# Causal attention on eight cores: chunks visited in the order 1, 2, 4, 3, rows of maxima copied by ScalarE, and scores that begin on the free row half

## The chip, the cores and the metric

The kernel runs on all 8 NeuronCores of one Trainium2 chip. Two cores share one of the four batches, and each returns half of its rows. The metric is the device time in microseconds of the slowest core. Nothing is exchanged between cores; core pairs differ only in their data.

## The reference, cut to what matters

```python
x = layernorm(L0_attn_x)                 # (4, 2048, 256), H = 16 heads, d = 16
q, k = split(x @ W_attn); v = heads(x)
scores = einsum('bhtd,bhsd->bhts', q, k) / sqrt(d)
scores = where(causal, scores, -1e9)
y = softmax(scores) @ v                  # the attention stage of the kernel
e = v[1:] - y[:-1]                       # error of each step
k2 = heads(x[:-1] @ W_k2)
qa = -leaky_relu(-q[1:] * scale, 0.02);  ka = sigmoid(0.02 * k2 * scale)
y2 = tril(qa @ ka.T) @ e                 # linear attention over the errors
out = L0_attn_x + (y + y2) @ W_proj + ffn(x)
# ffn: sigmoid(xr @ W_r) * (relu(xk @ W_k)**2 @ W_v), xr and xk mixed with the row before
```

## The kernel before, in words

Each core handles 2048 rows of one batch (the first core of a pair has its rows padded in front and hidden) and returns the last 1024. There are three stages, each a block of five engine programs: project (layer norm, q, k, k2, the feed-forward part), attention, and mix (linear attention, output projection). Only attention is changed.

**Cells and blocks.** The queries are cut into four chunks of 512 (`CH`), the 16 heads into four groups of four (`QH`). A pair of a chunk and a group is a cell; `cells` lists the 16 cells, chunk by chunk. In the texts chunks and groups count from 1, so cell (4,3) is chunk index 3 and group index 2 in the code. A cell of chunk c has 4c blocks (`blocks`), one for each 128 keys up to the causal edge. In the last four blocks of a cell, the diagonal ones, only 512, 384, 256 and 128 queries are left and a mask is added.

**Two passes for every cell.** The softmax needs each query's maximum first. In the first pass TensorE multiplies 128 queries of a head by up to 512 keys into one of three PSUM banks (`slot`, `SLOTS = 3`), line L1159, and VectorE takes the row maxima from it: L1347 where no mask is needed, L1342 with the mask. Each such step is a "unit" of the list `peaks`. A chunk 3 cell has 42 units and a chunk 4 cell 58. After the last unit of a cell `negate` (L1355, L1358, L1361) makes negated maxima in two fp16 parts, three units later TensorE turns them to rows ("turn", L1171) in a slot, and VectorE copies the rows to `mrow` (`keep_rows`, L1371). SP then stores them with four DMAs (`rows`, L1114) in two spare rows of the query tile `qst`, so that the second pass subtracts the maxima inside its matmul.

In the second pass TensorE makes, for each block, the scores of two heads (`scores`, L1187, masks L1194) in each of two PSUM tiles `score[half]`; ScalarE takes exp of each (L1322, 128 partitions x up to 1024 columns); and TensorE multiplies by the values into `acc` (`product`, L1210), one block behind. ScalarE copies `acc` out at the end of the cell (`copy_sums`, L1303).

**Row halves.** A query and key tile holds even heads on partitions 0 to 63 and odd heads on 64 to 127 (`HROWS = 64`). Peaks and scores use 64 rows of the array each, products all 128. `scores` always takes e = 0 first, that is the lower half.

**The order of TensorE's work** is planned when the program is built, by `order()`. The scores of cell g may begin when nine list entries behind its turn are issued (`AFTER_TURN`). The entries from there to the same point of the next cell are spread over the blocks of cell g in proportion to their columns, so the scores of a cell run beside the peaks of the next. `LEAD = 0.3` shifts cell g's starting goal by 0.3 x n/4 of that cell's entries (n the group index), in every chunk but the last visited. In the last cell but one the peaks are done three blocks before its end (`EARLY`); the last cell has no peaks beside it. Its blocks take the early work instead, from the second block on: for each of 8 tiles of 128 earlier rows a turn (L1224), VectorE's division (L1379, L1382), GpSimd's subtraction (L1275) and an addition to the state (L1233), in the slots.

**SP's queue** runs in order: for each cell the rows, and behind the rows of each chunk's second cell (for the first chunk too) the loads of the next chunk, six DMAs of 128 KB for its keys and six for its queries. `qst` has two buffers; before a third or fourth chunk uses one, GpSimd rewrites its spare rows (`hide`). Keys of all four chunks stay in their own tiles.

**Semaphores.** `peak_scored` counts entries scored by TensorE, `peak_read` entries read by VectorE, turns included; the entry w waits until entry w - 3 is read.

Of the kernel before, what the change touches and what calls it, by code (L numbers as in the profile page):

```python
# [21 lines left out]
P = 128  # L22
# [78 lines left out]
class FirstChunk:  # L101
# [4 lines left out]
        "peak_scored", "peak_read", "nmax_done", "scored", "exp_done", "pv_done", "acc_copied", "early_turned",  # L106
# [816 lines left out]
def attention_stage(nc, ap, scr, val, first, start, mix, w_proj, w_loaded):  # L923
# [7 lines left out]
    cells = [(c, n) for c in range(CPB) for n in range(NQ)]  # L931
# [45 lines left out]
    turn_of = {item[1]: w for w, item in enumerate(peaks) if item[0] == "turn"}  # L977

# [67 lines left out]

    with ExitStack() as ctx:
# [29 lines left out]
        nmax_done = steps_of["nmax_done"]  # L1077
        scored = steps_of["scored"]
# [19 lines left out]
        with nc.Block() as block:  # L1098
            @block.sync
            def _(sp):  # L1100
                def load(c):
                    sp.wait_ge(k_cleared[c], 1)
                    load_halves(sp, kst[c], K_HALVES, scr.k, c, k_loaded[c])
                    sp.wait_ge(q_cleared[c], 1 if c < BUFS else SHARE)
                    load_halves(sp, qst[c % BUFS], Q_HALVES, scr.q, c, q_loaded[c])


                def rows(g):
                    c, n = cells[g]
                    sp.wait_ge(peak_read, START + turn_of[g] + 1)  # L1110
                    for e in range(SHARE):
                        for i in range(HALVES):
                            row, head = HROWS * e + SH + i, PAIR * n
                            sp.dma_start(qst[c % BUFS][row:row + 1, head:head + PAIR, :  # L1114
                                                       ].rearrange("o a (i t) -> o (a i) t", t=P),
                                         mrow[g % 2][COLS // SHARE * e:COLS // SHARE * (e + 1), i, :]
                                         ).then_inc(m_loaded[g], 16)

                for g, (c, n) in enumerate(cells):
                    rows(g)  # L1120
                    if g == 1:
                        first.wait_stores(sp)
                        load(1)
                    if g == NQ * OWN_CHUNK + 2:

                        for i in range(2):
                            sp.wait_ge(y_stored[i], 16 * NQ * OWN_CHUNK // 2)
                        for b in range(EARLIER_BUFS - 1):
                            earlier[b].load(sp, EarlierInputs.TILES * b)
                    if g == NQ * (CPB - 1) + 1:  # L1130

                        b = EARLIER_BUFS - 1
                        assert (CPB - 2) % BUFS == 0
                        sp.wait_ge(pv_done, START + first_block[NQ * (CPB - 1)])
                        earlier[b].load(sp, EarlierInputs.TILES * b)
                    if n == 1 and 0 < c < CPB - 1:
                        load(c + 1)
                sp.dma_start(mix.vnext[:, :, :], scr.xn[BEFORE + 1:T + 1, :].rearrange("(i p) c -> p i c", p=P)
                             ).then_inc(mix.vnext_loaded, 16)
                sp.dma_start(w_proj[:, :, :], ap["w_proj"].rearrange("(k p) n -> p k n", p=P)).then_inc(w_loaded, 16)  # L1140
                for s in start.steps.values():
                    sp.sem_inc(s, START)
                for tile in range(EARLIER_BUFS * EarlierInputs.TILES, NE, EarlierInputs.TILES):

                    sp.wait_ge(early_added, START + tile - (EARLIER_BUFS - 1) * EarlierInputs.TILES)
                    earlier_of(tile)[0].load(sp, tile)

            @block.tensor
            def _(pe):
                def peak(w):  # L1150
                    _, g, unit = peaks[w]
                    c, n = cells[g]
                    if w == first_unit[g] and n == 0:
                        pe.wait_ge(q_loaded[c], 16 * LOADS)
                        pe.wait_ge(k_loaded[c], 16 * LOADS)
                    pe.wait_ge(peak_read, START + w - SLOTS + 1)
                    for i, h, seg, at in unit:
                        wd = width(g, i, seg)
                        last = nc.tensor.matmul(slot[w % SLOTS][:, at:at + wd],  # L1159
                                                qst[c % BUFS][rows_of(h), column(n, h), P * i:P * (i + 1)],  # L1160
                                                kst[seg][rows_of(h), column(n, h), 0:wd], start=True, stop=True)
                    last.then_inc(peak_scored, 1)

                def turn(w):
                    g = peaks[w][1]
                    dst = slot[w % SLOTS][:, :].bitcast(FP16)
                    pe.wait_ge(peak_read, START + w - SLOTS + 1)
                    pe.wait_ge(nmax_done, START + (g + 1) * NEGATE)
                    pe.sem_inc(gate, 1)
                    for i in range(HALVES):  # L1170
                        last = nc.tensor.transpose(dst[0:COLS, P * i:P * (i + 1)], npart[:, i, :], ident[:, :])  # L1171
                    last.then_inc(peak_scored, 1)

                def scores(b, half):
# [9 lines left out]
                    for e in range(2):  # L1184
# [3 lines left out]
                                                qst[c % BUFS][rows_of(h), column(n, h), t0:CH],  # L1188
                                                start=True, stop=not diag)
                    if diag:  # L1190
                        for part in range(2):
                            for e in range(2):
# [23 lines left out]
                def early_turn(j):  # L1216
                    x, use, i = earlier_of(j)
                    if j == 0:
                        pe.wait_ge(peak_read, START + len(peaks))
# [30 lines left out]
            def _(pool):  # L1250
# [5 lines left out]
                def hide(c, e):  # L1256
                    assert c + BUFS >= OWN_CHUNK
                    pool.wait_ge(pv_done, START + first_block[NQ * (c + 1)])
                    pool.wait_ge(q_cleared[1], 1)
                    if c:  # L1260
                        pool.wait_ge(q_cleared[c + BUFS - 1], SHARE)
                    if e:
                        pool.wait_ge(q_cleared[c + BUFS], e)
                    rows = slice(HROWS * e + HIDE_FROM, HROWS * (e + 1))
                    nc.gpsimd.tensor_copy(as_pairs(qst[c % BUFS][rows, :, :]),
                                          first.hide_pair[rows, :].bitcast(FP32).to_broadcast(
                                              [HROWS // 2, HP * CH // 2])).then_inc(q_cleared[c + BUFS], 1)
# [11 lines left out]
                for g, (c, n) in enumerate(cells):  # L1279
# [7 lines left out]
                    if n == NQ - 1 and c + BUFS < CPB:  # L1287
                        hide(c, 0)
                    if n == 0 and 0 <= c - 1 < CPB - BUFS:
                        hide(c - 1, 1)  # L1290

            @block.scalar
            def _(act):
# [10 lines left out]

                first.wait_stores(act)
# [6 lines left out]
                for c in range(1, CPB):  # L1312
                    nc.scalar.activation(as_pairs(kst[c][:, :, :]),
                                         first.fill_keys(c).to_broadcast([P, HP * CH // 2]), ACT.Copy
                                         ).then_inc(k_cleared[c], 1)
                for b, (g, j) in enumerate(blocks):
# [3 lines left out]
                    for half in range(2):  # L1320
                        act.wait_ge(scored, START + 2 * b + half + 1)
                        nc.scalar.activation(prob[(2 * b + half) % (2 * PROBS)][:, :, 0:wd], score[half][:, :, 0:wd],  # L1322
                                             ACT.Exp, scale=by).then_inc(exp_done, 1)
                    if g and j == 0:
                        copy_sums(g - 1)
# [3 lines left out]
            def _(dve):  # L1329
# [21 lines left out]
                def negate(g):  # L1351
                    dve.wait_ge(peak_read, START + last_unit[g] + 1)
# [11 lines left out]

                def keep_rows(w):
                    g = peaks[w][1]
                    dve.wait_ge(peak_scored, START + w + 1)
                    if g >= 2:

                        dve.wait_ge(m_loaded[g - 2], ROWS_STORED)  # L1370
                    nc.vector.tensor_copy(mrow[g % 2][:, :, :].rearrange("p s t -> p (s t)"),  # L1371
                                          slot[w % SLOTS][:, :].bitcast(FP16)[0:COLS, 0:HALVES * P]
                                          ).then_inc(peak_read, 1)

# [323 lines left out]
```

## Time and profile before

| | us |
|---|---|
| median of 3 runs | 559.97 (558.23 to 569.4) |
| profiled execution, slowest core | 559.48 |
| its span, first to last instruction (core 2) | 557.8 |
| spans of the eight cores | 552.6 to 557.8 |
| attention, last cell's sums copied | 507.14 to 507.74 |

The page gives busy time of each engine, and the span in 40 slices. A line number names the line of the program that made an instruction. A matmul's duration holds its latency: of two matmuls that follow each other on the same row half, the second starts 0.21 us after the first at 2.4 GHz (512 columns) though each shows 0.39. "PEclk" is the clock that was granted to TensorE as a share of 2.4 GHz: 1.00 is 2.4 and 0.50 is 1.2 GHz.

### The profile page before, as it was taken

The numbers are of one execution on the slowest core, as the hardware profiler recorded it, in microseconds if no ns is written. First come the engines' busy times: TensorE is split into PE (matmuls) and PEld (weight loads), VectorE is DVE, ScalarE is ACT, GpSimd is POOL, SyncE is SP. The second block draws the span as 40 slices with busy tenths as digits, with TensorE's granted clock in tenths as the row PEclk, the third lists the DMA queues.
The fourth block names the chain that finished last, engine by engine and source line by source line (L and its number), as shares of the span: only waits on it lengthen the run. The fifth ranks groups of instructions, "written<-read, shape, count | busy, mean of one in ns | idle before, by whom it ended". The sixth has DMA issues, their size and how long they took to land. (4 is left out here: it accounts for less than half of the span.)

```text
span 557.8 us, 10960 instructions; the slowest of 8 cores (552.6 to 557.8 us)
## 1 busy us (share of the span) xinstructions
PE 494.5 (89%) x4108; PEld 197.9 (35%) x4108; DVE 439.7 (79%) x1165; ACT 326.1 (58%) x412; POOL 51.2 (9%) x106
## 2 busy tenths in 40 slices
PE   0969998797899999899999999999899998997997
PEld 0545766132323233222222132322322222434885
DVE  2477282986989999999999999999999995213674
ACT  1165443444546776677676767688687887783000
POOL 1731000200010100030000000000000000211222
PEclk9979999567969999999999999999999999999999
DMA  8326931144101600000704000000200001402001
GB/s 202 99 76 207 209 114 38 39 64 72 40 16 34 107 19 4 19 21 2 114 2 153 0 2 2 2 1 1 79 0 2 2 1 35 137 1 78 12 20 48
DMA packets 29158, 28.88 MB, mean 52 GB/s; under 512 B 3505, under 2 KB 28338, under 8 KB 29106
## 3 DMA queue, kind: packets, MB, share of 16 engines
q1 hardware_dynamic: 26626, 24.26, 17.9%
q10 hardware_dynamic: 1840, 1.84, 1.1%
q0 software_dynamic: 640, 2.10, 1.0%
q8 instruction: 32, 0.52, 0.4%
q14 instruction: 20, 0.16, 0.1%
HBM read 16.52 MB, written 11.54 MB: 50 GB/s over the span
## 5 line engine op out<-in xcount | busy, mean ns | idle before, releaser
L1322 ACT ACTIVATE prob<-score 128x1024 f32<-128x1024 f32 (+3 forms) x320 | 271.3, 895 | 120.5 <-PE score L1194 69.1
L1347 DVE TENSOR_REDUCE pmax<-slot 128x1 f32<-128x512 f32 x384 | 239.4, 682 | 7.5 <-PE slot L1159 7.1
L1159 PE MATMUL slot<-kst,qst 64*128 64x512 f16 (+3 forms) x640 | 188.6, 368 | 25.3 <-DVE pmax L1342 7.2
L1187 PE MATMUL score<-qst,kst 64*128 64x512 f16 (+3 forms) x640 | 151.5, 356 | 2.4 <-ACT prob L1322 2.1
L1210 PE MATMUL acc<-prob,val 128*17 128x512 f32 (+3 forms) x1280 | 151.9, 547 | 0.2 <-ACT yraw L1303 0.2
L1159 PEld LDWEIGHTS slot<-kst,qst 64*128 64x128 f16 x640 | 50.4, 95 | 207.2 <-DVE pmax L1347 126.0
L1342 DVE CUSTOM_DVE_ANT_0 sums<-slot,mask_qk 128x256 bf16<-128x256 f32 (+3 forms) x256 | 111.0, 485 | 5.2 <-PE slot L1159 2.8
L1187 PEld LDWEIGHTS score<-qst,kst 64*128 64x128 f16 x640 | 38.2, 95 | 22.8 <-ACT prob L1322 11.4
L1194 PE MATMUL score<-mask_kq,pick 64*128 64x64 f16 x512 | 44.5, 196 | 0.0
L1194 PEld LDWEIGHTS score<-mask_kq,pick 64*128 64x128 f16 x512 | 34.8, 99 | 11.5 <-issue 1.6
L1210 PEld LDWEIGHTS acc<-prob,val 128*17 128x17 f32 x1280 | 21.6, 96 | 36.3 <-issue 31.7
L1588 ACT ACTIVATE ysumt<-obank 128x256 f32<-128x256 f32 x8 | 3.1, 384 | 43.1 <-PE obank L1516 43.1
L495 PE MATMUL pbank<-xnt,w_attn 128*128 128x512 f32 x64 | 28.2, 593 | 0.0
L1275 POOL TENSOR_TENSOR early_e<-early_y,earlier 128x256 f32<-128x256 f32 x6 | 4.4, 735 | 236.5 <-DVE early_y L1382 234.7
L1621 DVE TENSOR_TENSOR am<-abank,strict 128x512 f32<-128x512 f32 x32 | 20.4, 683 | 5.1 <-PE abank L1487 5.1
L484 PE MATMUL pbank<-p_ident,xn 128*128 128x128 f32 x32 | 6.0, 349 | 19.9 <-DVE xn L336 14.8
L1342 DVE DVE_READ_ACCUMULATOR2_ANT pmax<- 128x1 f32 x256 | 21.2, 83 | 0.0
L1379 DVE RECIPROCAL early_den<-slot 128x16 f32<-128x16 f32 x8 | 2.1, 258 | 21.0 <-PE slot L1224 21.0
L420 DVE TENSOR_SCALAR kat<-pbank,parity 128x512 f32<-128x512 f32 x4 | 2.8, 747 | 18.7 <-ACT kat L641 18.7
L597 ACT ACTIVATE part<-pbank,halfscale 128x512 f16<-128x512 f32 x16 | 10.7, 686 | 11.8 <-PE pbank L495 11.8
L495 PEld LDWEIGHTS pbank<-xnt,w_attn 128*128 128x128 f32 x64 | 12.4, 194 | 14.5 <-issue 14.2
L1285 POOL DMA_DIRECT2D y_scratch<-yt x8 | 4.6, 571 | 133.0 <-ACT yt L1303 133.0
(156 smaller groups left out, 358.5 us busy)
## 6 DMA issues: line engine op xcount, KB each, us to landing
kst<-k_scratch SPq DMA_DIRECT2D x24, 128.0 KB, 4.2
qst<-q_scratch SPq DMA_DIRECT2D x24, 128.0 KB, 5.9
x_all<-x_in SPq DMA_DIRECT2D x4, 512.0 KB, 9.7
xn_scratch<-xn SPq DMA_DIRECT2D x4, 512.0 KB, 5.3
q_scratch<-part SPq DMA_DIRECT2D x8, 256.0 KB, 3.3
k_scratch<-part SPq DMA_DIRECT2D x8, 256.0 KB, 2.9
y_scratch<-yt POOLq DMA_DIRECT2D x8, 256.0 KB, 2.3
earlier<-y_scratch SPq DMA_DIRECT2D x3, 512.0 KB, 4.9
```

Source lines behind the costliest of these rows:

```text
L484: last = nc.tensor.transpose(bank[k][:, P * j:P * (j + 1)], xn[c % 2][:, j, P * k:P * (k + 1)], ident[:, :])
L495: last = nc.tensor.matmul(bank[2 + m][:, :], w_attn[:, k, P * m:P * (m + 1)], xt[:, k, 1:CH + 1], start=(k == 0), stop=(k == CB - 1))
L597: nc.scalar.activation(part[:, m, 0, :], bank[2 + m][:, :], ACT.Copy, scale=first.halfscale[:, m // CB:m // CB + 1]).then_inc(hi_done, 1)
L1159: last = nc.tensor.matmul(slot[w % SLOTS][:, at:at + wd], qst[c % BUFS][rows_of(h), column(n, h), P * i:P * (i + 1)], kst[seg][rows_of(h), ...
L1187: last = nc.tensor.matmul(score[half][:, e, 0:wd], keys, qst[c % BUFS][rows_of(h), column(n, h), t0:CH], start=True, stop=not diag)
L1194: last = nc.tensor.matmul(score[half][:, e, queries], first.pick[part][rows, :], first.mask_kq[rows, :], start=False, stop=(part == 1))
L1210: last = nc.tensor.matmul(acc[PAD * h:PAD * h + VW, cut(c, j):CH], val[:, j, VW * (QH * n + h):VW * (QH * n + h + 1)], p[:, h % 2, 0:wd], ...
L1285: pool.dma_start(scr.y[n, :, CH * c:CH * (c + 1)], yt[g % 2][:, :]).then_inc(y_stored[g % 2], 16)
L1322: nc.scalar.activation(prob[(2 * b + half) % (2 * PROBS)][:, :, 0:wd], score[half][:, :, 0:wd], ACT.Exp, scale=by).then_inc(exp_done, 1)
L1342: last = nc.vector.tensor_tensor_reduce(out=sums[w % SLOTS][:, at:at + wd], in0=src, in1=mask_qk[:, CH - wd:CH], scale=1.0, scalar=LOWEST, ...
L1347: last = nc.vector.tensor_reduce(dst, src, AX.X, ALU.max)
L1621: nc.vector.tensor_tensor(am[k % 2][:, a, :, :], abank[a][:, :, :], strict[:, :].unsqueeze(1).to_broadcast([P, QH, P]), ALU.mult).then_inc ...
```

## The change

Three things:

1. `ORDER = (0, 1, 3, 2)`: the cells of chunk 4 come before those of chunk 3. Tiles and semaphores of queries go by the place in this order (`visit`), those of keys by the chunk. The load behind the second cell of chunk 2 fetches the keys of chunks 3 and 4 and the queries of chunk 4; the next one only the queries of chunk 3. The lead applies to every chunk but the last visited, which is now chunk 3.
2. `keep_rows` moves from VectorE to ScalarE, with a semaphore `rows_kept` of its own. ScalarE does it behind the exp of the last scores that stand before the turn in TensorE's order. `peak_read` counts units only; TensorE's wait for a slot goes to one semaphore or the other, and SP's rows wait for `rows_kept`.
3. `first_half`: each pair of scores begins on the row half that the last peak before it did not use.

```diff
-    cells = [(c, n) for c in range(CPB) for n in range(NQ)]
+    ORDER = (0, 1, 3, 2)
+    visit = ORDER.index
+    cells = [(c, n) for c in ORDER for n in range(NQ)]
...
-            goal[g] += int(LEAD * n / NQ * (ready[g + 1] - ready[g])) if c + 1 < CPB else 0
+            goal[g] += int(LEAD * n / NQ * (ready[g + 1] - ready[g])) if visit(c) + 1 < CPB else 0
...
+    other_half, first_half = 1, {}
+    for kind, which, half in steps:
+        if kind == "peak" and peaks[which][0] == "unit":
+            other_half = 1 - peaks[which][2][-1][1] % SHARE
+        elif kind == "scores":
+            first_half[which, half] = other_half
+
+    turns_behind, part = {}, -1
+    for kind, which, _ in steps:
+        if kind == "scores":
+            part += 1
+        elif kind == "peak" and peaks[which][0] == "turn":
+            turns_behind.setdefault(part, []).append(which)
...
                 def rows(g):
                     c, n = cells[g]
-                    sp.wait_ge(peak_read, START + turn_of[g] + 1)
+                    sp.wait_ge(rows_kept, START + g + 1)
...
-                    if n == 1 and 0 < c < CPB - 1:
-                        load(c + 1)
+                    if n == 1 and 0 < visit(c) < CPB - 1:
+                        v = visit(c) + 1
+                        for seg in range(max(ORDER[:v]) + 1, ORDER[v] + 1):
+                            load_keys(seg)
+                        load_queries(v)
...
+                def wait_slot(w):
+                    if w < SLOTS:
+                        return
+                    if peaks[w - SLOTS][0] == "turn":
+                        pe.wait_ge(rows_kept, START + peaks[w - SLOTS][1] + 1)
+                    else:
+                        pe.wait_ge(peak_read, START + units_to[w - SLOTS])
...
-                    for e in range(2):
+                    halves = (first_half[b, half], 1 - first_half[b, half])
+                    for e in halves:
                         h = 2 * half + e
...
+                def keep_rows(w):
+                    g = peaks[w][1]
+                    act.wait_ge(peak_scored, START + w + 1)
+                    if g >= 2:
+                        act.wait_ge(m_loaded[g - 2], ROWS_STORED)
+                    nc.scalar.activation(mrow[g % 2][:, :, :].rearrange("p s t -> p (s t)"),
+                                         slot[w % SLOTS][:, :].bitcast(FP16)[0:COLS, 0:HALVES * P], ACT.Copy
+                                         ).then_inc(rows_kept, 1)
...
                         nc.scalar.activation(prob[(2 * b + half) % (2 * PROBS)][:, :, 0:wd], score[half][:, :, 0:wd],
                                              ACT.Exp, scale=by).then_inc(exp_done, 1)
+                        for w in turns_behind.get(2 * b + half, []):
+                            keep_rows(w)
...
                 for w in range(len(peaks)):
-                    if peaks[w][0] == "turn":
-                        keep_rows(w)
-                    else:
+                    if peaks[w][0] == "unit":
                         reduce(w)
```

## Rows read from the trace of the kernel before

**Rows 1.** The page, part 1: busy us, share of the span, weight loads (PEld)
```profile
PE 494.5 (89%) x4108; PEld 197.9 (35%) x4108; DVE 439.7 (79%) x1165; ACT 326.1 (58%) x412; POOL 51.2 (9%) x106
```

**Rows 2.** Busy time by stretch: steady stage, and scores of cell (4,3)
```profile
180.00:460.00 280.00, 262.39 (x2191) 72.33 (x2188) 275.11 (x678) 204.30 (x241) 7.84 (x7) 1.00 0.12 27
439.29:466.82 27.53, 26.54 (x198) 6.22 (x197) 27.17 (x66) 23.76 (x26) 0.00 (x0) 1.00 0.00 1
```

**Rows 3.** VectorE's timeline: start us, us, engine, line; ends of cells' peaks
```profile
207.62 0.19 DVE L1355 TENSOR_REDUCE nmax<-pmax 128x16 f32<-128x32 f32 x1
...
234.72 0.20 DVE L1355 TENSOR_REDUCE nmax<-pmax 128x16 f32<-128x48 f32 x1
...
316.89 0.20 DVE L1355 TENSOR_REDUCE nmax<-pmax 128x16 f32<-128x48 f32 x1
...
354.76 0.22 DVE L1355 TENSOR_REDUCE nmax<-pmax 128x16 f32<-128x64 f32 x1
...
466.82 0.22 DVE L1355 TENSOR_REDUCE nmax<-pmax 128x16 f32<-128x64 f32 x1
```

**Rows 4.** Timeline around copies of the rows, VectorE and SP's DMA issues
```profile
174.59 0.27 DVE L1371 COPY mrow<-slot 16x256 f16<-16x256 f16 x1
...
357.12 0.27 DVE L1371 COPY mrow<-slot 16x256 f16<-16x256 f16 x1
...
357.31 3.18 DVE L1347 TENSOR_REDUCE pmax<-slot 128x1 f32<-128x512 f32 x5
357.41 2.67 SPq L1114 DMA_DIRECT2D qst<-mrow  x4
...
394.74 2.48 DVE L1347 TENSOR_REDUCE pmax<-slot 128x1 f32<-128x512 f32 x4 [0.25 <-PE slot L1159]
```

**Rows 5.** ScalarE: two rows of its timeline, one of its groups by form
```profile
446.59 3.90 ACT L1322 ACTIVATE prob<-score 128x1024 f32<-128x1024 f32 x4 [0.54 <-PE score L1187]
...
497.14 7.20 ACT L1322 ACTIVATE prob<-score 128x1024 f32<-128x1024 f32 x8 [0.23 <-PE score L1187]
...
L1588 ACT ACTIVATE ysumt<-obank 128x256 f32<-128x256 f32 x8 | 3.1, 384 | 43.1 <-PE obank L1516 43.1
```

**Rows 6.** TensorE's timeline, a block with three peaks in cell (4,3)
```profile
461.91 0.39 PE L1159 MATMUL slot<-kst,qst 64*128 64x512 f16 x1
461.91 0.60 PE L1187 MATMUL score<-qst,kst 64*128 64x512 f16 x2
...
463.86 0.39 PE L1159 MATMUL slot<-kst,qst 64*128 64x512 f16 x1
```

**Rows 7.** TensorE's timeline, cells (4,3) and (4,4), and ScalarE's last copy
```profile
467.76 0.34 PE L1187 MATMUL score<-qst,kst 64*128 64x384 f16 x2
...
471.95 0.60 PE L1187 MATMUL score<-qst,kst 64*128 64x512 f16 x4
...
489.36 0.61 PE L1187 MATMUL score<-qst,kst 64*128 64x512 f16 x4
...
490.89 0.66 PE L1224 MATMUL slot<-m_ident,earlier 128*128 128x128 f32 x4
...
491.93 0.61 PE L1187 MATMUL score<-qst,kst 64*128 64x512 f16 x4
...
500.44 0.39 PE L1187 MATMUL score<-qst,kst 64*128 64x512 f16 x2
...
507.14 0.60 ACT L1303 ACTIVATE yraw<-acc 128x512 f32<-128x512 f32 x1 [0.53 <-PE acc L1210]
```

**Rows 8.** Busy time by stretch around a fall of the granted clock
```profile
148.00:152.00 4.00, 3.18 (x27) 1.16 (x25) 4.00 (x11) 2.38 (x4) 0.54 (x1) 1.00 0.00 0
...
152.00:163.00 11.00, 10.23 (x77) 3.44 (x73) 8.33 (x24) 2.81 (x7) 0.00 (x0) 0.53 0.08 27
```

**Rows 9.** The page, part 6: DMA issues, KB each, us from issue to landing
```profile
qst<-q_scratch SPq DMA_DIRECT2D x24, 128.0 KB, 5.9
```

More of the change, by code:

```diff
@@ L977, in attention_stage @@
     turn_of = {item[1]: w for w, item in enumerate(peaks) if item[0] == "turn"}
+    units_to = []
+    for item in peaks:
+        units_to.append((units_to[-1] if units_to else 0) + (item[0] == "unit"))
     def column(n, h):
@@ L1077, in attention_stage @@
         nmax_done = steps_of["nmax_done"]
+        rows_kept = steps_of["rows_kept"]
         scored = steps_of["scored"]
@@ L1100, in _, with load_keys, load_queries @@
             def _(sp):
-                def load(c):
+                def load_keys(c):
                     sp.wait_ge(k_cleared[c], 1)
                     load_halves(sp, kst[c], K_HALVES, scr.k, c, k_loaded[c])
-                    sp.wait_ge(q_cleared[c], 1 if c < BUFS else SHARE)
-                    load_halves(sp, qst[c % BUFS], Q_HALVES, scr.q, c, q_loaded[c])
+                def load_queries(v):
+                    sp.wait_ge(q_cleared[v], 1 if v < BUFS else SHARE)
+                    load_halves(sp, qst[v % BUFS], Q_HALVES, scr.q, ORDER[v], q_loaded[v])
                 def rows(g):
                     c, n = cells[g]
-                    sp.wait_ge(peak_read, START + turn_of[g] + 1)
+                    sp.wait_ge(rows_kept, START + g + 1)
                     for e in range(SHARE):
@@ L1113, in rows @@
                             row, head = HROWS * e + SH + i, PAIR * n
-                            sp.dma_start(qst[c % BUFS][row:row + 1, head:head + PAIR, :
+                            sp.dma_start(qst[visit(c) % BUFS][row:row + 1, head:head + PAIR, :
                                                        ].rearrange("o a (i t) -> o (a i) t", t=P),
@@ L1122, in _ @@
                         first.wait_stores(sp)
-                        load(1)
+                        load_keys(ORDER[1])
+                        load_queries(1)
                     if g == NQ * OWN_CHUNK + 2:
@@ L1153, in peak @@
                     if w == first_unit[g] and n == 0:
-                        pe.wait_ge(q_loaded[c], 16 * LOADS)
-                        pe.wait_ge(k_loaded[c], 16 * LOADS)
-                    pe.wait_ge(peak_read, START + w - SLOTS + 1)
+                        pe.wait_ge(q_loaded[visit(c)], 16 * LOADS)
+                        for seg in range(c + 1):
+                            pe.wait_ge(k_loaded[seg], 16 * LOADS)
+                    wait_slot(w)
                     for i, h, seg, at in unit:
@@ L1191, in scores @@
                         for part in range(2):
-                            for e in range(2):
+                            for e in halves:
                                 rows, queries = rows_of(e), slice(HROWS * part, HROWS * (part + 1))
@@ L1218, in early_turn @@
                     if j == 0:
-                        pe.wait_ge(peak_read, START + len(peaks))
+                        pe.wait_ge(peak_read, START + units_to[-1])
+                        pe.wait_ge(rows_kept, START + NG)
                         pe.wait_ge(start.consts, MixStart.MADE)
@@ L1285, in _ @@
                         pool.dma_start(scr.y[n, :, CH * c:CH * (c + 1)], yt[g % 2][:, :]).then_inc(y_stored[g % 2], 16)
[L1287 to L1290, printed above, removed]
+                    v = visit(c)
+                    if n == NQ - 1 and v + BUFS < CPB:
+                        hide(v, 0)
+                    if n == 0 and 0 <= v - 1 < CPB - BUFS:
+                        hide(v - 1, 1)
             @block.scalar
@@ L1315, in _ @@
                                          ).then_inc(k_cleared[c], 1)
+                for w in turns_behind.get(-1, []):
+                    keep_rows(w)
                 for b, (g, j) in enumerate(blocks):
@@ L1363, in negate @@
                                                    ).then_inc(nmax_done, 1)
[L1365 to L1373, printed above, removed]
                 def early_attention(j):
```

28 lines of the change are left out of this document (14 added, 14 removed).

## The prediction, made before the changed kernel ran

> **What bounds the kernel now.** I read the page first: TensorE is busy 89% of the span and VectorE 79%, so either could be the bound [rows 1]. The stretches decide it. Between 180 and 460 us VectorE is busy 275.1 of 280 us, TensorE 262.4 (its matmuls are pipelined, so that includes their latency) and ScalarE 204.3 [rows 2]. Through this stage VectorE sets the pace: it reduces the peaks (row maxima) that TensorE puts into three slots. Its ends of cell show it: three cells of chunk 3 lie between 234.72 and 316.89, 27.4 us each, three of chunk 4 between 354.76 and 466.82, 37.4 us each [rows 3]. At 466.8 the last peaks are read; from then to the last copy at 507.14 VectorE has nothing to do there and TensorE and ScalarE finish alone [rows 3, 7]. So the attention stage is VectorE's work plus all time in which VectorE waits, and the change is counted in these two. Before and behind it the project and mix stages are untouched.
>
> **The order, at the transition from chunk 4 to chunk 3.** The planner fills the scores of one cell with the peaks of the next. Cell (4,4) has 16 blocks of scores and used to be last; now its scores stand over the peaks of cell (3,1), a chunk 3 cell of 42 units and a turn. The lead constant has put int(0.3 x 3/4 x 43) = 9 of these 43 ahead of it, so 34 are left: VectorE's work is 34/43 x 27.4 = 21.7 us, 21.5 without the rows' copy. The scores need more:
> - 12 full blocks. ScalarE's two exps take 0.97 us each back to back (four in 3.90 us [rows 5]), 1.94 a block. TensorE with three peaks in the block takes 463.86 - 461.91 = 1.95 [rows 6]; here there are 2 or 3. I take 2.0: 24.0 us.
> - 4 diagonal blocks. The last three of cell (4,3), which had no peaks beside them, run from 467.76 to 471.95: 4.2 us [rows 7]; the first I put at 2.2, and some 7.7 peaks at 0.2 us, half of them beside a score on the other row half, add 0.8.
> - ScalarE's copy of the sums and the new copy of the rows, 0.8 us together.
>
> Sum 32.0 us against 21.5: VectorE idles **10.5 us**. Low end: ScalarE alone, 13 x 1.94 + 3.3 for the shorter exps + 0.9 = 29.4, so 8. High end: cell (4,3)'s 27.5 us for 13 blocks, 2.1 each [rows 2], plus 4.2, its boundaries and late peaks, 34, so 12.5.
>
> **The order, at the end.** Now 12 blocks of chunk 3 are left instead of 16. The early work (a turn and an addition for each of 8 tiles, one tile a block from the second block on) stays, and makes blocks TensorE-bound: scores and product 490.89 - 489.36 = 1.53, turn and addition 491.93 - 490.89 = 1.04, 2.57 us a block [rows 7]. Before, the ninth block's scores start at 491.93 and the sums are copied at 507.14: 15.2 us. Now the ninth block is diagonal. The four diagonal blocks took 507.14 - 500.44 = 6.7 us; they now carry what early work is left, one turn and two additions, 1.04 and half of it again, 1.6: 8.3. The end comes **6.9 us** sooner (6 to 8.5, as far as the additions fit in waits). The tail of the cell before it, three diagonal blocks, is the same. Elsewhere the order moves peaks between cells without a gap: cell (2,4) now takes 46 entries (34 before), the first three cells of chunk 4 60 to 63 (59), of chunk 3 43 in 12 blocks (46), all paced by VectorE as before.
>
> **The keys.** The load behind cell (2,2) now brings two chunks of keys: 18 DMAs of 128 KB instead of 12, six more issues on SP's queue ahead of the queries. One of that size lands 5.9 us after its issue at the median [rows 9]. They start at about 175, after that cell's rows, and chunk 4's first peak is wanted after 207.6 [rows 3, 4]: cost nothing. The cover is 20 us; without it each microsecond of delay would be one of VectorE's. The next load has only queries left.
>
> **The copy of the rows.** On VectorE one copy shows 0.27 us, but the next reduction starts 0.19 later (357.12 to 357.31) [rows 4]: 0.2 us each. At some turns VectorE waits right after the copy anyway (0.25 at 394.74 [rows 4]), and in the first cells TensorE at half clock is the late one; so I count 12 of 16: **2.4 us** (0 to 3.5). ScalarE gets 16 copies of 256 columns from PSUM. A 128x256 one took 0.384 us [rows 5]; it uses Copy, which runs among the exps already. Behind it are queued the next exps, and for those wait the scores two halves on and the product. ScalarE is free 27% of 180 to 460 [rows 2]: nothing there, and in the 32.0 us above it is counted. The new waits: TensorE's third peak after a turn now waits for ScalarE, which may still have up to an exp and a half (1.5 us) ahead of the copy; meanwhile VectorE has the two other slots, 2 x 0.62 us, and what it had queued. SP issues the rows' DMAs (2.67 us in all [rows 4]) up to a microsecond later or earlier than now; scores of the cell start nine peaks, 5.6 us, behind the turn. Cost nothing, with 1 us a turn as the upper bound.
>
> The Trainium skill speaks against this move: ScalarE: Activation LUTs, "Rules for kernel authors", sends plain arithmetic to VectorE, and budgets some 0.3 us and 0.83 ns an element for an ACTIVATE. By it a copy would be an estimated 0.51 us and the total 0.1 longer; the 128x256 row has 0.384 and decides.
>
> **The free row half.** Two matmuls on different row halves do run together: at 461.91 a peak and a score start at the same time, and the next starts 0.21 later [rows 6]. Before, scores always begin on half 0; of 320 pairs, 147 follow a peak on half 0 and are turned round. But what counts is how long the whole run takes between two products. For halves 0 | 0 1 | 1 the turned order 0 | 1 0 | 1 takes two passes of 0.21 instead of three; when the next peak is on half 0 or a third peak follows, the lost half is filled later and nothing is won. And where VectorE sets the pace the win is a wait. Bounds: 0, and all of VectorE's idle time in the steady stage, 4.9 us [rows 2]. I take **0.5**, nearer to 0, since TensorE is the bound in few blocks.
>
> **Sum** against the profiled execution (559.5 us; its span 557.8, the median of runs 560.0): 559.5 + 10.5 - 6.9 - 2.4 - 0.5 = **560.2 us**. The order by itself loses some 3.6, the copy wins most of it back.
>
> **The rivals.**
> - *The clock falls in cell (2,4), slower.* Its 46 entries in 8 blocks (7, 6, 6, 6, 8, 6, 4, 3) leave TensorE waiting more than any long cell before. In cell (1,4), with 8, 6, 4, 3 entries, TensorE was at 2.4 GHz with VectorE busy 4.00 of 4 us and itself 3.18; then it fell to 1.2 GHz, and over 152 to 163 VectorE was busy only 8.33 of 11 us [rows 8], a quarter lost, 2.7 us. One such stretch gives 563; all 28.7 us of the cell at that rate, 28.7 / 0.757 - 28.7 = 9.2 us, 569.4. It passes the median from the first microseconds. Against it: all but the first of these blocks have a full product of 1.05 us. Chance 0.2. The Trainium skill has this rule too (TensorE: Matmul & The Clock Gate, "What's actually happening": throttled is the default and activity releases it).
> - *The gap fills, faster.* The scores of (4,4) run at ScalarE's floor (-2.6), the end wins 8 instead of 6.9 (-1.1) and the free half takes half of VectorE's 4.9 us of waits (-2): 554.5. For it: eight exps ran in 7.20 us without a gap [rows 5]. Against: with peaks between, ScalarE waited 0.54 before every four. Chance 0.2.
> - *ScalarE holds the slot.* If the copy comes behind one and a half exps and TensorE, stuck at the slot, holds up a product too, 1 us at each of 12 turns: 572. Chance 0.05.
> - *The turned pairs do nothing at all*: 560.7, inside the forecast.
>
> **How the numbers follow.** Forecast (556 to 564) 0.53, clock 0.2, gap fills 0.2, slot 0.05, else 0.02. The range reaches to the clock rival's far end and below the faster rival: 551 to 569.5. 2% is about what can be told from no change, 549 and 571: faster 0.06 (beyond the faster rival's own sum), same 0.86, slower 0.08 (the slot, and the clock with the high end of the gap).
>
> **What would show it.** VectorE: 9 to 11 us idle in the scores of cell (4,4), at about 371 to 403 us of the span; the copy gone from its line. Attention's last cell about 26 us instead of 33. ScalarE: 16 copies of 0.38 us. No wait on rows kept of over 0.5 us by TensorE. The granted clock at 1.00 in cell (2,4). I am wrong if (4,4)'s scores take under 29 or over 34 us, if a load of keys is waited for, or if VectorE loses time at the turns.

## Result: 1.0% slower, and the profile after

The changed kernel took 565.8 us at the median (563.9 to 566.6, 4 runs), the kernel before 560.1; the ratio is 1.0102 (95% interval 1.0068 to 1.0136). The forecast was 560.2 us, no change that can be told, with a range up to 569.5. A few executions of either kernel, such as the one of 569.4 us before, ran slower on a whole die; no ratio counts them.

The page of the changed kernel, its busy times and the granted clock in 40 slices of 14.1 us, and the clock's line of the kernel before (slices of 13.9 us):

```profile
span 563.7 us, 10965 instructions; the slowest of 8 cores (557.1 to 563.7 us)
...
PE 497.8 (88%) x4108; PEld 198.2 (35%) x4108; DVE 438.7 (78%) x1149; ACT 331.1 (59%) x428; POOL 52.1 (9%) x106
...
PEclk9979999578779999689999999999999999999999
```
```profile
PEclk9979999567969999999999999999999999999999
```

Against [rows 1] VectorE lost 1.0 us of work and ScalarE gained 5.0. New is the dip of the clock in slices 17 and 18. ScalarE's copies of the sums mark the cells; these end cells (2,3), (2,4), (4,1), (4,2), (4,3), (4,4), (3,3) and (3,4) on the slowest core (one copy each, start us first):

```profile
224.56 0.60 ACT L1340 ACTIVATE yt<-acc 128x512 f32<-128x512 f32 x1 [0.43 <-PE acc L1245]
256.59 0.60 ACT L1340 ACTIVATE yt<-acc 128x512 f32<-128x512 f32 x1 [0.27 <-PE acc L1245]
296.75 0.60 ACT L1340 ACTIVATE yraw<-acc 128x512 f32<-128x512 f32 x1
337.19 0.60 ACT L1340 ACTIVATE yraw<-acc 128x512 f32<-128x512 f32 x1
375.41 0.61 ACT L1340 ACTIVATE yraw<-acc 128x512 f32<-128x512 f32 x1
406.42 0.60 ACT L1340 ACTIVATE yraw<-acc 128x512 f32<-128x512 f32 x1
...
487.70 0.60 ACT L1340 ACTIVATE yraw<-acc 128x512 f32<-128x512 f32 x1
513.03 0.60 ACT L1340 ACTIVATE yraw<-acc 128x512 f32<-128x512 f32 x1 [0.53 <-PE acc L1245]
```

Busy time by stretch (us; PE, PEld, DVE, ACT, POOL, then the granted clock, the DMA share and GB/s): cell (4,4), the last cell (3,4), and cell (2,4) of that core.

```profile
375.41:406.42 31.01, 30.57 (x263) 7.51 (x263) 22.20 (x50) 28.74 (x35) 0.00 (x0) 1.00 0.01 2
487.70:513.03 25.33, 24.81 (x234) 11.25 (x234) 5.94 (x18) 19.31 (x25) 5.85 (x8) 1.00 0.23 75
224.56:256.59 32.03, 28.25 (x180) 7.20 (x180) 27.75 (x64) 14.57 (x18) 0.54 (x1) 0.79 0.03 9
```

VectorE idles 31.01 - 22.20 = 8.8 us in cell (4,4), and in the last cell 25.33 us go by where it was 32.9. Cell (2,4) took 32.0 us at a granted clock of 0.79, with VectorE idle for 4.3 of them. On core 1 the clock stayed up, and the same cell took 28.4 (copies at 222.46 and 250.86), with VectorE idle for 0.8 us:

```profile
222.00:251.00 29.00, 23.95 (x190) 6.94 (x189) 28.17 (x65) 14.76 (x20) 0.54 (x1) 1.00 0.03 10
```

The eight cores show 28.4 once and 30.1 to 32.0 seven times for this cell; at full clock all other cells from (2,2) on agree between cores within 0.2 us. So one can read each cell of each run. Lengths of cells in the one profiled execution of each kernel, us, on the cores without a fall in the cell (the last column is the length of (2,4) over all eight cores; the names of the runs are explained with the experiments):

| kernel | (4,1) | (4,2) | (4,3) | (4,4) | (3,1) | (3,2) | (3,3) | (3,4) | (2,4), all cores |
|---|---|---|---|---|---|---|---|---|---|
| before | 37.5 | 37.4 | 35.0 | 32.9 | 29.4 | 29.6 | 31.6 | 29.5 | 21.4 to 22.6 |
| changed | 40.2 | 40.4 | 38.2 | 31.0 | 27.7 | 27.7 | 25.9 | 25.3 | 28.4 to 32.0 |
| order only | 40.0 | 40.4 | 38.2 | 31.0 | 27.7 | 27.7 | 25.9 | 25.3 | 29.7 to 30.8 |
| halves back | 40.2 | 40.4 | 38.2 | 31.0 | 27.7 | 27.7 | 25.9 | 25.3 | 30.1 to 32.0 |
| order back | 37.5 | 37.4 | 35.1 | 32.9 | 29.4 | 29.6 | 31.6 | 29.5 | 21.3 to 22.4 |
| product first, old order | 37.0 | 36.9 | 35.1 | 32.9 | 29.4 | 29.0 | 31.6 | 29.5 | 21.3 to 22.4 |
| copy twice, old order | 37.5 | 37.4 | 35.2 | 32.9 | 29.4 | 29.6 | 31.6 | 29.6 | 21.6 |
| no lead in chunk 4 | 37.9 | 37.4 | 37.4 | 32.1 | 27.7 | 27.7 | 25.9 | 25.3 | 29.0 to 30.6 |
| no lead, chunk 2 even | 37.5 | 37.4 | 37.4 | 32.1 | 27.7 | 27.7 | 25.9 | 25.3 | 23.4 to 24.6 |
| product first | 37.0 | 36.9 | 36.9 | 32.1 | 27.2 | 27.2 | 25.9 | 25.3 | 23.4 to 24.6 |
| product first, copy back | 37.2 | 37.1 | 37.1 | 32.1 | 27.4 | 27.4 | 25.8 | 25.3 | 23.4 to 24.5 |

### The profile page after: what moved, and what is told of

Its sections match the earlier page's. It is cut to its first block and busy times, and to the rows that moved or that the text cites. A ratio compares the mean times of both kernels' runs of the same rounds, so it can differ in the third digit from the quotient of the medians.

```text
span 563.7 us, 10965 instructions; the slowest of 8 cores (557.1 to 563.7 us)
## 1 busy us (share of the span) xinstructions
PE 497.8 (88%) x4108; PEld 198.2 (35%) x4108; DVE 438.7 (78%) x1149; ACT 331.1 (59%) x428; POOL 52.1 (9%) x106
## 5 line engine op out<-in xcount | busy, mean ns | idle before, releaser
L1193 PE MATMUL slot<-kst,qst 64*128 64x512 f16 (+3 forms) x640 | 192.0, 374 | 25.8 <-DVE pmax L1392 9.0
L1245 PE MATMUL acc<-prob,val 128*17 128x512 f32 (+3 forms) x1280 | 154.5, 554 | 0.2 <-ACT yraw L1340 0.2
L1222 PEld LDWEIGHTS score<-qst,kst 64*128 64x128 f16 x640 | 38.2, 95 | 32.2 <-ACT prob L1370 21.9
L1392 DVE DVE_READ_ACCUMULATOR2_ANT pmax<- 128x1 f32 x256 | 21.3, 83 | 0.0
L597 ACT ACTIVATE part<-pbank,halfscale 128x512 f16<-128x512 f32 x16 | 10.5, 685 | 11.6 <-PE pbank L495 11.6
L495 PEld LDWEIGHTS pbank<-xnt,w_attn 128*128 128x128 f32 x64 | 12.1, 190 | 14.2 <-issue 13.7
## 6 DMA issues: line engine op xcount, KB each, us to landing
x_all<-x_in SPq DMA_DIRECT2D x4, 512.0 KB, 12.9
```

What stands on the lines that cost most here:

```text
L495: last = nc.tensor.matmul(bank[2 + m][:, :], w_attn[:, k, P * m:P * (m + 1)], xt[:, k, 1:CH + 1], start=(k == 0), stop=(k == CB - 1))
L597: nc.scalar.activation(part[:, m, 0, :], bank[2 + m][:, :], ACT.Copy, scale=first.halfscale[:, m // CB:m // CB + 1]).then_inc(hi_done, 1)
L1193: last = nc.tensor.matmul(slot[w % SLOTS][:, at:at + wd], qst[visit(c) % BUFS][rows_of(h), column(n, h), P * i:P * (i + 1)], kst[seg][rows ...
L1222: last = nc.tensor.matmul(score[half][:, e, 0:wd], keys, qst[visit(c) % BUFS][rows_of(h), column(n, h), t0:CH], start=True, stop=not diag)
L1245: last = nc.tensor.matmul(acc[PAD * h:PAD * h + VW, cut(c, j):CH], val[:, j, VW * (QH * n + h):VW * (QH * n + h + 1)], p[:, h % 2, 0:wd], ...
L1392: last = nc.vector.tensor_tensor_reduce(out=sums[w % SLOTS][:, at:at + wd], in0=src, in1=mask_qk[:, CH - wd:CH], scale=1.0, scalar=LOWEST, ...
```

## The experiments

All ratios are to the kernel before on the same chip, with 95% intervals.

**The three parts by themselves.** Each edit is to the changed kernel. Order only (code is cut; the semaphores stay those of the changed kernel):

```diff
-                    halves = (first_half[b, half], 1 - first_half[b, half])
+                    halves = (0, 1)
...
-                        for w in turns_behind.get(2 * b + half, []):
-                            keep_rows(w)
...
+                    nc.vector.tensor_copy(mrow[...], slot[w % SLOTS][...]).then_inc(rows_kept, 1)
```

> Only the order of the chunks is changed; the copy of the rows is VectorE's again and scores begin on half 0. Main theory (the terms of the prediction hold, and what was missed is the granted clock in cell (2,4)): the gap and the shorter end give +1.7 us by the stages read from the changed kernel (cell (4,4) 31.0 us of scores against 21.7 of VectorE's work, last cell 25.3 against 32.9), the clock some +3, so 564 to 567, with falls of the clock in cell (2,4) on most cores. Rival A (ScalarE's copy holds slots and costs time): the order alone is cheaper than the whole change, 562 or less. Rival B (the turned row halves cost time): the same direction, and the run with only the halves undone shows it too.

Measured: 1.0098 (1.0059 to 1.0137), like the whole change. The loss is the order's. Rival A asked for 562 us or less, a ratio of 1.0035, below the interval; rival B is looked at with the halves alone.

Copy back on VectorE (the second and third parts of that edit):

> The changed kernel with the copy of the rows back on VectorE. Main theory: 1 to 2.4 us slower than the changed kernel's 565.8 (0.2 us for each turn at which VectorE sets the pace). Rival A (the copy on ScalarE costs): 1 us or more faster.

Measured: 1.0102 (1.0065 to 1.0138), the very ratio of the changed kernel. The ratios alone would allow a difference of 2 us either way; the cells are sharper. Against the changed kernel cell (2,2) is 0.2 us longer, (4,1) and (3,3) are 0.1 us shorter each, and the other cells from (2,1) on are equal where the clock stayed up. The copy on ScalarE gains next to nothing: this part of the theory missed too.

Halves back (`halves = (0, 1)` alone):

> The changed kernel with every pair of scores beginning on half 0. Main theory: 0 to 1 us slower than the changed kernel. Rival B (the turned order costs, by making TensorE's waits denser or the clock lower): faster by 1 us or more.

Measured: 1.0082 (1.0048 to 1.0117), not told apart from the changed kernel. Every cell behind (2,4) has the same length within 0.03 us, so the turned pairs do nothing there, and rival B doesn't hold there either.

Order back (`ORDER = (0, 1, 2, 3)`):

> The changed kernel with the chunks in the order 1, 2, 3, 4: ScalarE's copy and the free row half alone. Main theory: no fall of the clock in cell (2,4), and 2 to 3 us faster than the kernel before, 557 to 558. Rival A or B: 560 or more.

Measured: 1.0003 (0.9964 to 1.0042). No gain that can be told: the interval leaves out the 2.9 us that the prediction gave to copy and halves together. Cells (2,1) to (4,2) on the slowest core, before and with the order back:

```profile
164.82:439.29 274.47, 256.09 (x2161) 71.74 (x2161) 269.28 (x669) 197.07 (x236) 10.26 (x9) 1.00 0.13 29
```
```profile
165.06:439.32 274.26, 255.96 (x2161) 71.57 (x2161) 267.43 (x659) 199.64 (x246) 10.25 (x9) 1.00 0.14 29
```

VectorE has 269.28 - 267.43 = 1.9 us less work, ten copies of 0.2 us, and waits 1.6 us more (6.8 where it was 5.2). The time that the copies gave back became waiting. The join of cells says why. TensorE's and VectorE's timeline of this run (core 0) at the turn of cell (4,2), with ScalarE's copy:

```profile
390.06 1.88 DVE L1397 TENSOR_REDUCE pmax<-slot 128x1 f32<-128x512 f32 x3
390.89 0.22 PE L1205 MATMUL slot<-a_ident,npart 128*16 128x128 f16 x1 [0.98 <-DVE pmax L1397]
...
391.00 1.02 PE L1245 MATMUL acc<-prob,val 128*17 128x512 f32 x5
391.20 0.37 ACT L1347 ACTIVATE mrow<-slot 16x256 f16<-16x256 f16 x1 [0.30 <-PE slot L1205]
...
391.96 0.39 PE L1193 MATMUL slot<-kst,qst 64*128 64x512 f16 x1
...
392.38 1.89 DVE L1397 TENSOR_REDUCE pmax<-slot 128x1 f32<-128x512 f32 x3 [0.44 <-PE slot L1193]
```

TensorE stands 0.98 us at the turn until VectorE has read a slot, then makes a product of a microsecond, and only then the next peak. VectorE is through its three units and waits 0.44 us. In the kernel before the wait was 0.25 [rows 4], with the 0.2 us copy ahead of it: the copy sat in a wait. The same holds in the kernel before where no product stands behind the turn but scores do, as at the turn of cell (3,2), with VectorE waiting 0.40 us:

```profile
264.21 0.27 DVE L1371 COPY mrow<-slot 16x256 f16<-16x256 f16 x1
264.40 1.27 DVE L1347 TENSOR_REDUCE pmax<-slot 128x1 f32<-128x512 f32 x2
266.07 4.36 DVE L1347 TENSOR_REDUCE pmax<-slot 128x1 f32<-128x512 f32 x7 [0.40 <-PE slot L1159]
```

Two runs test this from both sides.

**Two copies instead of one.** Old order, copy on VectorE, done twice. The free row half is still in it, unlike in the kernel before:

```diff
+                    nc.vector.tensor_copy(first.sums[w % SLOTS][...], slot[w % SLOTS][...])
                     nc.vector.tensor_copy(mrow[g % 2][...], slot[w % SLOTS][...])
```

> The order 1, 2, 3, 4, the copy of the rows on VectorE, and done twice (the first into a scratch tile), 0.2 us more of VectorE at each of 16 turns than the kernel before. By the prediction's term (each copy counts 0.2 us at 12 turns): 2.4 us slower than the kernel before, and cells of chunks 3 and 4 0.2 us longer each. If a copy is covered by VectorE's waits for TensorE: under 1 us slower, cells within 0.1 us of their length.

Measured: 1.0025 (0.9999 to 1.0050), 1.4 us by the ratio, between the two forecasts. The cells are split as well. (2,1), (3,1), (3,2), (3,3), (4,1), (4,2) and (4,4) keep their length to the hundredth or two; the first six of these are the cells in which VectorE waited 0.25 to 0.40 us behind the copy before. (2,2), (2,3), (2,4), (3,4) and (4,3) are 0.15 to 0.2 us longer, 0.9 us together. So at six turns the copy is hidden in a wait, and at five a further one is paid nearly in full. Taking it away, with the order back, made only (2,2) and (2,4) shorter, by 0.2 and 0.1 us, and (2,3) and (4,3) 0.1 us longer. VectorE's timeline shows the second copy 0.2 us behind the first:

```profile
393.05 0.27 DVE L1407 CAST sums<-slot 16x256 bf16<-16x256 f16 x1
393.25 0.27 DVE L1409 COPY mrow<-slot 16x256 f16<-16x256 f16 x1
```

**The product ahead of the turn.** Base is the kernel with chunk 2 spread evenly and no lead in chunk 4 (below).

```diff
+    for at in range(len(steps) - 1):
+        if steps[at][0] == "peak" and peaks[steps[at][1]][0] == "turn" and steps[at + 1][0] == "product":
+            steps[at], steps[at + 1] = steps[at + 1], steps[at]
```

> The kernel with chunk 2 spread evenly and no lead in chunk 4, and in TensorE's order every product that stood right behind a turn put ahead of it (5 or 6 joins of cells). Theory (at these joins VectorE waits 0.44 us for TensorE, whose product stands between the turn and the next peak while TensorE itself had waited 0.98 us for the slot): the wait goes at each of these joins, 1.5 to 2.5 us lower than without, 557.5 to 558.5. Rival (TensorE is as full as VectorE through the cell and makes the time up later): no difference over 0.5 us, as with the copy.

Measured: 554.1 us, 0.9882 (0.9851 to 0.9914), the fastest of all; its base was at 0.9983 (0.9956 to 1.0011). Seven joins were turned round. The one at the turn of cell (4,3): the product fills the time in which VectorE reads the slot, the turn waits for nothing, and VectorE's five reductions run through.

```profile
315.35 3.08 DVE L1402 TENSOR_REDUCE pmax<-slot 128x1 f32<-128x512 f32 x5
...
316.19 0.27 PE L1210 MATMUL slot<-a_ident,npart 128*16 128x128 f16 x2
316.49 0.37 ACT L1352 ACTIVATE mrow<-slot 16x256 f16<-16x256 f16 x1 [0.30 <-PE slot L1210]
```

Six cells with such a join, (2,1), (4,1), (4,2), (4,3), (3,1) and (3,2), are 0.5 us shorter each, 3.2 us together, where 1.5 to 2.5 were forecast for all. The seventh is cell (1,4), which took 13.8 to 15.0 us in the base and now 12.1 to 12.9, a gain of 1.7 at the mean that was not forecast. The ratios differ by more than the forecast too, by 5.7 us.

The same with the copy back on VectorE:

> The same with the copy of the rows back on VectorE. If the copy was hidden only by the wait for the product behind the turn, it now shows: 1 to 2.4 us slower than the kernel with the product first. If VectorE has some slack in every cell whatever stands at the join: under 0.5 us.

Measured: 0.9926 (0.9892 to 0.9960), 0.4% or 2.5 us behind, though the two intervals overlap. The cells carry the reading: now the copy counts, 0.2 us in each of the six cells named above and in (2,3), 1.3 us together. In the timeline the reductions follow 0.2 us behind the copy, with no wait:

```profile
319.66 0.27 DVE L1412 COPY mrow<-slot 16x256 f16<-16x256 f16 x1
319.86 4.34 DVE L1389 TENSOR_REDUCE pmax<-slot 128x1 f32<-128x512 f32 x7
```

The rest of the 2.5 us is no copy. Cell (2,1) took 22.5 us with the product first and 23.8 to 24.0 here on seven cores, but their clock fell in it; on core 5, where it didn't, the cell took 22.7, the 0.2 us of the copy. Cores 5 and 4:

```profile
160.16:182.86 22.70, 20.05 (x174) 6.18 (x172) 22.19 (x69) 13.75 (x18) 2.42 (x2) 1.00 0.45 68
```
```profile
160.75:184.61 23.86, 21.43 (x174) 6.41 (x173) 22.20 (x69) 13.74 (x17) 2.42 (x2) 0.93 0.41 64
```

With the product first two cores of eight had a fall in that cell (some 24.4 us). Whether the copy brought the others about is not shown. So 0.2 us a copy was right in size, and wrong in where it applied.

The old order with the product first:

> The order 1, 2, 3, 4 with ScalarE's copy and the free row half, and the product ahead of the turn at 4 joins. By the theory of the join 1 to 2 us below the kernel before, 558 to 559; by the rival no difference.

Measured: 0.9944 (0.9916 to 0.9972) against 1.0003 without, 3 us, more than the 1 to 2 forecast. Cells (3,2), (4,1), (4,2) are 0.5 us shorter each; the rest is again cell (1,4), 11.6 to 12.7 us instead of 13.3 to 15.1. The turn of cell (2,1) falls there. Stretches on the slowest core of the run with the order back (first two), then of this one:

```profile
140.00:152.00 12.00, 10.27 (x107) 4.09 (x107) 11.95 (x41) 6.62 (x10) 1.08 (x2) 1.00 0.07 24
152.00:164.00 12.00, 10.89 (x78) 3.48 (x78) 9.03 (x24) 4.07 (x8) 0.00 (x0) 0.57 0.07 25
```
```profile
136.00:148.00 12.00, 10.05 (x113) 4.14 (x113) 11.94 (x40) 7.43 (x12) 0.55 (x1) 1.00 0.07 24
148.00:160.00 12.00, 10.76 (x99) 3.91 (x95) 10.90 (x30) 5.24 (x9) 0.54 (x1) 0.86 0.07 25
```

With the product moved the clock falls there for a shorter time (0.86 instead of 0.57), and VectorE loses 1.1 us of 12 instead of 3.0. Over the eight cores the granted clock of cell (1,4) was 0.56 to 0.74 with the order back and 0.85 to 1.00 in this run.

**VectorE's gap in cell (4,4).** No lead in chunk 4:

```diff
-            goal[g] += int(LEAD * n / NQ * (ready[g + 1] - ready[g])) if visit(c) + 1 < CPB else 0
+            goal[g] += int(LEAD * n / NQ * (ready[g + 1] - ready[g])) if c < CPB - 1 and visit(c) + 1 < CPB else 0
```

> The changed kernel without the planner's lead in chunk 4, so that cell (4,4) has 43 entries beside its 16 blocks instead of 34, and the three cells ahead of it 59 instead of 63, 63 and 60. Main theory (VectorE's gap in cell (4,4) is real and costs the total): the three cells get 5.5 us shorter together, cell (4,4) 1 to 2 us longer, total 3.5 to 4.5 us lower than the changed kernel, near 561.5. Rival (cell (4,4) is already paced by VectorE and TensorE together): (4,4) grows by 5 us and the total stays.

Measured: 0.9991 (0.9968 to 1.0014), 6 us less than the changed kernel, where 3.5 to 4.5 were forecast. Cells (4,1) to (4,3) are 6.1 us shorter together and (4,4) 1.1 longer, 5.0 in all. Cell (4,4) with 43 entries, VectorE busy 27.51 of 32.06 us where it was 22.20 of 31.01:

```profile
366.09:398.15 32.06, 31.34 (x276) 8.19 (x276) 27.51 (x68) 28.98 (x35) 0.00 (x0) 1.00 0.01 2
```

This one constant is worth nearly the whole loss: 5.0 us by the cells of the 5.7. The lead moves peaks ahead, out of the cell that they would stand beside. Before a next cell with fewer peaks it takes work away from the place where VectorE has nothing to do.

**The clock in cell (2,4).** Fed: half of every unit's columns scored once more in that cell.

```diff
+    FED_FROM, FED_TO = turn_of[2 * NQ - 1] + 10, turn_of[2 * NQ] + 10
...
                         wd = width(g, i, seg)
+                        if FED_FROM <= w < FED_TO:
+                            nc.tensor.matmul(slot[...][:, at:at + wd // 2], qst[...], kst[...][..., 0:wd // 2],
+                                             start=True, stop=True)
```

> The changed kernel in which TensorE scores the first half of every unit's columns once more in cell (2,4), just ahead of the unit itself and into the same place (46 entries, 0.11 us for 256 columns): it adds TensorE work where TensorE waits for VectorE, and nothing else. Main theory (the cell is long because the clock falls there): the granted clock stays at 1.00 in the cell on all cores, its scores take 28.4 to 29.5 us as on the one core of the changed kernel without a fall, and the total is 2 to 3.5 us lower than the changed kernel's, 562 to 564. Rival (the cell is paced by something else, the clock only follows): 30 to 32 us as before or more, and the total not lower.

Measured: 1.0142 (1.0104 to 1.0179), slower. Two cores without a fall took 29.2 us in the cell, against 28.4 without the added work; the other six still had a fall, shorter (granted clock of the cell 0.94 instead of 0.79 to 0.89), and took 30.1 to 30.8, and two of them 26.8 instead of 24.2 in the cell before it. More work kept the clock up in part and cost what it gave. The clock forecast (1.00 on all cores, 2 to 3.5 us less in total) missed. Half a confirmation at most. One such core (core 0):

```profile
224.00:257.00 33.00, 29.61 (x246) 9.61 (x238) 30.43 (x68) 16.93 (x21) 2.00 (x3) 0.95 0.04 14
```

Chunk 2 spread evenly:

```diff
+        for n in range(NQ):
+            goal[NQ + n] = ready[NQ + n] + (0, 8, 15, 22)[n]
```

> The changed kernel with the entries of chunk 2's four cells spread evenly: 37, 36, 36, 37 instead of 29, 29, 36, 46 (shifts of 0, 8, 15 and 22 entries instead of the lead's). Nothing else changes. Main theory: the densest cell has no fall of the clock, cells of chunk 2 take 22.5 to 23.5 us each, and the total is 2 to 3.5 us lower than the changed kernel, 562 to 564. Rival (any stretch in which VectorE sets the pace by this much brings a fall): the falls move to an earlier cell and the total stays.

Measured: 1.0092 (1.0066 to 1.0119). Cell (2,4) with 37 entries took 23.4 us on five cores and 24.4 to 24.6 on three, whose clock fell for a moment; chunk 2's four cells take 90.1 us, against 93.0 in the changed kernel with its fall and 89.6 on core 1 without. But cell (2,1) now had falls on three cores (25.0 to 25.4 instead of 23.1), so six cores of eight still had a fall somewhere in chunk 2. The total moved by under 1 us, and a gain of the 2 to 3.5 us forecast isn't seen, though the two intervals would still allow the low end of it. The rival has the better of it, without being shown.

Both together:

> Both: chunk 2 spread evenly and no lead in chunk 4. Main theory: the two gains add, 6 to 8 us lower than the changed kernel, 558 to 560, about the kernel before. Rival: as in the two runs by themselves.

Measured: 0.9983 (0.9956 to 1.0011), the gain of the lead alone; the even spread adds nothing that can be told.

## Why the prediction missed what it missed

The measured 565.8 us lies 5.6 us above the forecast and outside its own band, 556 to 564; it is inside the range because the range reached out to a rival. Here is where the time went. The last two cells on the slowest core before; then of the changed kernel on core 1, whose clock stayed up from (2,1) on, cells (2,1) to (4,3), cells (3,1) and (3,2), and cell (3,3). Cell (4,4) and the last cell are as shown above.

```profile
439.29:474.27 34.98, 31.95 (x274) 8.17 (x273) 28.02 (x70) 28.81 (x35) 0.00 (x0) 1.00 0.06 16
474.27:507.14 32.87, 31.54 (x282) 12.58 (x282) 5.95 (x18) 26.85 (x33) 5.88 (x8) 1.00 0.17 57
```
```profile
161.29:369.67 208.38, 190.20 (x1559) 52.82 (x1559) 202.52 (x492) 144.10 (x176) 10.24 (x9) 1.00 0.16 33
400.68:456.10 55.42, 51.71 (x453) 14.75 (x452) 53.52 (x135) 42.93 (x54) 0.00 (x0) 1.00 0.07 21
456.10:482.06 25.96, 22.49 (x209) 6.20 (x208) 17.93 (x53) 21.43 (x28) 0.00 (x0) 1.00 0.08 26
```

The cells from (2,1) on sum to 342.3 us before and 346.1 on core 1 after: +3.8, where the forecast's terms give 10.5 - 6.9 - 2.4 - 0.5 = +0.7. Split into VectorE's work and its waits, and rounded, the 3.8 are: work -1.1, the gap +8.8, the last cell -7.5, the last cell but one +1.1 (8.0 us of waits, 7.0 before), all other cells +2.6 (7.8, 5.2 before).

- **VectorE's gap** (forecast 10.5 us): 8.8. Cell (4,4) took 31.0, the sum said 32.0, and VectorE had 22.2 us of work in it instead of 21.5. Right in kind, somewhat large. The lead in chunk 4, worth 5.0 us against the kernel before, was in this sum already (34 entries instead of 43); it explains the loss and not the miss.
- **The shorter end** (6.9): 7.5.
- **The cell before it** ("the same"): VectorE waits 1.1 us more there than in the last cell but one of before. This was put at nothing; its cause stays open.
- **The keys** (nothing): TensorE waits for no load of keys. The one load that it waits for is the queries of chunk 2, at about 130 us, in both kernels.
- **The copy of the rows** (2.4): next to nothing. This is the step that failed. It took a row at which VectorE waited behind the copy for an exception, and the wait was there at six of the eleven turns from cell (2,1) on. With the order back VectorE had 1.9 us less work and 1.6 us more waits. In the new order it is the same: the cells of the first two lines of the changed kernel above, with the copy back on VectorE, have 4.6 + 1.5 us of waits instead of 5.9 + 1.9 (lines below). So 1.6 of the 2.6 us of new waits are the time that the copies gave back; the other 1.0 comes with the order, and its cause stays open. VectorE busy 98% of a stage was read as "each of its instructions counts". TensorE waited over 0.5 us for ScalarE's copy once on the slowest core, 0.6 us in an early cell. Copy back gave 1.0102, the copy done twice cost 0.9 us at five turns and nothing at six, and once the product is out of the way the copy costs 0.2 us in seven cells.
- **The free half** (0.5): nothing that can be seen; halves back 1.0082.
- **The clock**, a rival with chance 0.2, came true: cell (2,4) took 1.7 to 3.6 us more on seven of eight cores. This is the largest single part of what the forecast lacked, and it takes the time past 564. It should have had more than 0.2, since eight cores draw and the slowest counts. That the fall makes the cell long is read from cores of one run side by side; the two runs meant to take the fall away only shortened or moved it. The Trainium skill's rule named there (TensorE: Matmul & The Clock Gate, "What's actually happening"), that activity releases the throttle, agrees with the traces as far as they go: TensorE was busy 23.95 of 29.0 us around this cell on core 1, 83%, against 256.09 of 274.47, 93%, in the full cells before, and the added matmuls raised the granted clock of the cell, where it still fell, to 0.94; it had been between 0.79 and 0.89.

The run with the copy back on VectorE, on core 5, which had no fall from (2,1) on; cells (2,1) to (4,3), then (3,1) and (3,2):

```profile
162.06:370.88 208.82, 190.50 (x1562) 52.85 (x1559) 204.19 (x503) 142.37 (x169) 10.24 (x9) 1.00 0.15 33
401.89:457.32 55.43, 51.70 (x453) 14.75 (x452) 53.91 (x137) 42.17 (x52) 0.00 (x0) 1.00 0.07 21
```

The slowest core, with its fall, sums to 349.5 us from (2,1) on, 7.2 more than the slowest before; it reached (2,1) 1.3 us sooner, and 5.9 is what the two spans differ by. The start of (2,1) varies by some 4 us from core to core in either kernel.

The prediction also set a figure of the Trainium skill (ScalarE: Activation LUTs, "Rules for kernel authors") against the move to ScalarE. The 0.3 us stand there for an ACTIVATE whose bias is a pointer operand, and this copy is given no bias, so the estimate of 0.51 us did not bear on it; it took 0.365.

## What to carry to other kernels

An engine busy 98% of a stage may still wait in the same place at many turns; before a saved instruction is counted, look at what the engine does right behind it, and put the other engine's long instruction ahead of the hand-over rather than behind it. When pieces of unequal size change their order, every constant that leans work from one to the next has a direction and must be turned too. Where eight cores each may or may not lose their clock in a stretch, forecast the slowest.

## What the runs showed of the hardware

- The clock's fall is not a matter of the program alone: in the same cell with the same instructions one core stayed at 2.4 GHz and seven fell to 1.2 GHz for part of it.
- Even the last cell, TensorE busy nearly throughout, had falls on some cores of some runs: 26.9 us instead of 25.3. Product-first's slowest core, granted 0.94:

```profile
473.55:500.46 26.91, 26.39 (x234) 11.49 (x234) 5.94 (x18) 19.31 (x25) 5.87 (x8) 0.94 0.20 66
```

- Putting one product ahead of a turn changed how long the clock stayed low over the next 12 us, worth 1.7 us in cell (1,4) in the new order and 2.7 in the old, at the mean of eight cores of one execution each.
- ScalarE's copy of 16x256 fp16 from PSUM took 0.365 us, near the 0.384 of the 128x256 fp32 copy [rows 5]: with an eighth of the partitions it is hardly shorter.
